# Moving the first half's gates, half-wise rounding, a feed-forward product and the token placement in a four-stage Flamingo block

**Profiler page.** The page is one execution under the profiler, slowest core; times in us unless marked ns, Lnnn a source line. Parts: engine busy times, 40 slices in busy tenths (PEclk is TensorE's granted clock), DMA queues, the critical chain, the costliest instruction groups (busy, mean ns, idle before and its releaser), DMA issues.

```text
span 657.2 us, 9281 instructions
## 1 busy us (share of the span) xinstructions
PE 596.5 (91%) x3603; PEld 393.2 (60%) x3603; DVE 327.0 (50%) x772; ACT 217.8 (33%) x508; POOL 71.0 (11%) x69
## 2 busy tenths in 40 slices
PE   6989999999979899999995489776699999999997
PEld 4755344444555778999994267445365555555653
DVE  3686766588746551212223567689624223221543
ACT  2543665656633363122114454381110000000100
POOL 0052000000017002232221000000100100000000
PEclk9999999999989969999998589687699999999999
DMA  8900000000016235999982000600443553330000
GB/s 204 331 13 17 1 1 1 2 2 2 2 33 205 71 126 185 335 332 347 341 308 67 0 0 6 220 0 1 135 138 96 188 206 96 97 96 1 0 26 25
DMA packets 25194, 69.93 MB, mean 106 GB/s; under 512 B 5142, under 2 KB 12918, under 8 KB 21318
## 3 DMA queue, kind: packets, MB, share of 16 engines
q1 hardware_dynamic: 21798, 58.16, 26.9%
q0 software_dynamic: 3360, 11.28, 4.9%
HBM read 64.62 MB, written 4.80 MB: 106 GB/s over the span
## 4 chain that ended last, share of the span: by engine, by line
PE 83%; DVE 8%; ACT 4%; DMA 2%; issue 1%; POOL 1%; SPq 0%; DVEq 0%; ACTq 0%; POOLq 0%
PE bank L1869 20%; PE bank L1457 12%; PE bank L1736 8%; PE bank L1749 7%; PE bank L1588 7%; PE bank L1905 7%; PE bank L1562 5%; PE bank L1606 3%; PE bank L1797 2%; PE bank L1531 2%; PE bank L1779 2%; PE bank L1594 1%; ACT region L1362 1%; PE bank L1800 1%; PE bank L1787 1%
## 5 line engine op out<-in xcount | busy, mean ns | idle before, releaser
L1869 PE MATMUL bank<-region,kvT 128*128 128x400 f32 x384 | 132.4, 506 | 0.3 <-DVE region L1080 0.3
L1869 PEld LDWEIGHTS bank<-region,kvT 128*128 128x128 f32 x384 | 73.4, 193 | 56.5 <-issue 3.4
L1086 DVE TENSOR_TENSOR region<-xT,stage 128x800 f32<-128x800 f32 x30 | 29.7, 991 | 73.7 <-PE bank L1869 73.5
L690 DVE TENSOR_REDUCE nmax<-bank 100x2 f32<-100x722 f32 x64 | 55.2, 904 | 16.4 <-PE bank L1562 15.9
L1736 PEld LDWEIGHTS bank<-stage,region 128*128 128x128 f32 x448 | 52.1, 192 | 1.4 <-issue 0.8
L1736 PE MATMUL bank<-stage,region 128*128 128x128 f32 x448 | 52.4, 275 | 0.5 <-ACT stage L1306 0.5
L1749 PE MATMUL bank<-region,stage 128*128 128x256 f32 x224 | 50.7, 379 | 0.0
L1749 PEld LDWEIGHTS bank<-region,stage 128*128 128x128 f32 x224 | 41.5, 190 | 5.1
L1905 PE MATMUL bank<-region,kvt 128*128 128x400 f32 x128 | 43.9, 500 | 0.0
L1588 PE MATMUL bank<-xT,kvt 64*121 64x400 f32 (+1 forms) x144 | 38.9, 543 | 1.5 <-ACT kvT L1285 0.6
L888 DVE TENSOR_SCALAR stage<-bank,stage 128x128 f32<-128x128 f32 x56 | 15.8, 344 | 48.8 <-PE bank L1736 48.8
(11 more groups left out here) (328 smaller groups left out, 903.6 us busy)
## 6 DMA issues: line engine op xcount, KB each, us to landing
region<-in_e_w SPq DMA_DIRECT2D x28, 1024.0 KB, 5.1
kvT<-in_p_qkv SPq DMA_DIRECT2D x32, 384.0 KB, 3.1
stage<-w_dram POOLq DMA_DIRECT2D x2, 1600.0 KB, 12.2
stage<-in_t_f SPq DMA_DIRECT2D x1, 2048.0 KB, 14.8
kvt<-in_p_o SPq DMA_DIRECT2D x1, 2048.0 KB, 9.5
stage<-in_e_b SPq DMA_DIRECT2D x14, 128.0 KB, 6.5
region<-in_ctxT SPq DMA_DIRECT2D x3, 541.5 KB, 14.5
stage<-w_dram POOLq DMA_DIRECT2D x1, 1200.0 KB, 9.1
```

Of the source, the lines that this page charges most:

```text
L690: dve.tensor_reduce(nmax[:, b % 2, at_h:at_h + 9:8], banks[0:N, bank:bank + 2, 0:M], AX.X, ALU.max, negate=True)\
L1086: dve.tensor_tensor(x_w[n % NW], xT[:, :, at_h], w_bc[h][:, None, e, :].to_broadcast([P, 2, HT]), ALU.mult).then_inc(S["xw_done"], 1)
L1869: ins = pe.matmul(psum[3 * h + j][:, 0:HT], p_w[n % NP][:, k, j * HE:(j + 1) * HE], x_w[n % NW][:, k, :], start=e == 0 and k == 0, stop=e ...
```

**Old kernel.**

| | us |
|---|---|
| median of 3 runs (658.64 to 660.91) | 660.27 |
| profiled execution, its own time | 658.99 |
| its span | 657.2 |
| PE busy | 596.5 (91%) |
| DVE busy | 327.0 (50%) |
| ACT busy | 217.8 (33%) |
| POOL busy | 71.0 (11%) |

**Computes.**

```python
x = x + tanh(g_xattn[0]) * cross_attention(ln(x), ctx)        # 16 heads, then relu(out @ W1 + b1) @ W2 + b2
x = x + tanh(g_ffn[0])   * top1_moe(ln(x))                    # 8 experts, 256 -> 1024 -> 256
x = x + tanh(g_xattn[1]) * bitnet_attention(ln(x), ctx)
x = x + tanh(g_ffn[1])   * expert_attention(ln(x))            # 16 experts' q, k, v, o

def bitnet_linear(x, W, b):            # ternary weights, int8 activations
    w_scale = max(mean(abs(W)), 1e-5)
    qW = sign(W) * (abs(W) > 0.5 * w_scale)
    i_scale = max(max(abs(x)), 1e-8) / 127    # one maximum over the whole tensor
    return round(x / i_scale) @ qW.T * (w_scale * i_scale) + b

# bitnet_attention: image = bitnet(bitnet(ctx, d2v), img)
fused = bitnet_linear(x, W_txt, b_txt)
for Wa, ba in ((W_att0, b_att0), (W_att1, b_att1)):
    kv = bitnet_linear(image, Wa, ba); k = concatenate([kv, kv])
    fused = fused + 0.1 * softmax(fused @ k.T / 16) @ k
h = relu(bitnet_linear(concatenate([fused, mean(image)]), W_f1, b_f1))
out = bitnet_linear(h, W_f2, b_f2)

# expert_attention: gates from cosine similarity
logits = normalise(x) @ normalise(sim) - sigmoid(gates)
mask = logits > 0, or the two largest where none is
w = softmax(relu(logits), over the mask)
q, k, v = sum_e w[e] * (x @ proj[e]);  o = softmax(q @ k.T / sqrt(128)) @ v
out = sum_e (w[e] * o) @ o_proj[e]
```

**Patch.** First attention: the seventh context layer is split around a score wave, the eighth comes behind the last one, and f2's ternary weights are made behind the split of the maxima. The first product of the feed-forward works by token halves; the first half's four parts are put into the last two turns of the loop, with their ScalarE eviction, and the second layer's first item comes before the wait for the last heads. Placement: the slot matrix is written and multiplied in two halves; five context layers, not six, precede the expert loop, and three follow it. Bitnet attention: the rounding is split by token halves, ScalarE scaling the second; the sum of the two text halves is formed in PSUM and evicted into fsum, the separate halves (fT) are evicted by VectorE. Its feed-forward: f1 by token halves; the bias of f2 is added to x beforehand, so that the residual is one operation an item. Last stage: VectorE rounds the first half, handles its residual and norm (two items on VectorE, two on ScalarE), rounds the rest between, then computes the first half's gates; the second half's residual and norm come behind the first weighed tokens. TensorE runs the second half's second product behind the first half's gate scores.

```diff
-            sp.wait_ge(S["pv_mm"], B)
+            sp.wait_ge(S["pv_mm"], 3)
             sp.dma_start(w_2, d["w_2"]).then_inc(S["w1_small_in"], 16)
...
             score_maxima(0, 1)
-            dve.wait_ge(S["sum_read"], 1)
-            thresholds(6, 7)
-            ternarise("f2")
...
             score_maxima(0, 2)
             score_maxima(0, 3)
             split_maxima(0)
+            dve.wait_ge(S["sum_read"], 1)
+            thresholds(6, 7)
+            ternarise("f2")
...
-            dve.tensor_tensor(at_slot, along_b(const("slot", N), SLOTS),
-                              r_s[:, :, None].to_broadcast([N, B, SLOTS]), ALU.is_equal).then_inc(S["placed"], 1)
+            for h in range(2):
+                bs = slice(4 * h, 4 * h + 4)
+                dve.tensor_tensor(at_slot[:, bs], const("slot", N)[:, None, :].to_broadcast([N, 4, SLOTS]),
+                                  r_s[:, bs, None].to_broadcast([N, 4, SLOTS]), ALU.is_equal).then_inc(S["placed"], 1)
...
-            scale_of(4, 12, ("txt",))
-            quantise(qx.rearrange("p k t -> p (k t)"), xT[:, :, :].rearrange("p k t -> p (k t)"), q_tmp, 12)\
-                .then_inc(S["quantised"], 1)
-            dve.wait_ge(S["txt_out"], 4)
-            dve.tensor_tensor(fsum, fT[:, 0, :], fT[:, 1, :], ALU.add).then_inc(S["fsum_done"], 1)
+            input_scale(4, 12)
+            dve.sem_inc(S["in_scale"], 1)
+            dve.tensor_scalar(half_of(q_tmp, 0), half_of(xT, 0), scol[:, 15:16], MAGIC, ALU.mult, ALU.add)
+            output_scale(12, ("txt",))
+            dve.tensor_scalar(half_of(qx, 0), half_of(q_tmp, 0), MAGIC, None, ALU.subtract)\
+                .then_inc(S["half_rounded"], 1)
+            dve.wait_ge(S["act_scaled"], 1)
+            dve.tensor_scalar(half_of(qx, 1), half_of(q_tmp, 1), MAGIC, MAGIC, ALU.add, ALU.subtract)\
+                .then_inc(S["half_rounded"], 1)
+
+            def text_out(n):
+                m, half = n % 2, n // 2
+                dve.wait_ge(S["txt_mm"], 2 + n + half)
+                dve.tensor_scalar(fT[:, m, half * HT:(half + 1) * HT], psum[TEXT_BANK[n]][:, 0:HT], scol[:, 42:43],
+                                  cols[:, 14 + m:15 + m], ALU.mult, ALU.add).then_inc(S["f_out"], 1)
...
+            dve.scalar_tensor_tensor(x[:, :, :], rows[0:N, None, 768:1024].to_broadcast([N, B, D]), tg[0:N, 1:2],
+                                     x[:, :, :], ALU.mult, ALU.add)
...
             def third_residual(h):
...
-                        link(dve.scalar_tensor_tensor(tmp256[:, b % 2, :], psum[b % 4][0:N, 0:D], scol[0:N, 46:47],
-                                                      rows[0:N, 768:1024], ALU.mult, ALU.add))
-                        dve.scalar_tensor_tensor(x[:, b, :], tmp256[:, b % 2, :], tg[0:N, 1:2], x[:, b, :],
+                        bank, at = RESULT[b]
+                        dve.wait_ge(S["f2_mm"], b + 1 if h == 0 else B)
+                        dve.scalar_tensor_tensor(x[:, b, :], psum[bank][0:N, at:at + D], scol[0:N, 28:29], x[:, b, :],
                                                  ALU.mult, ALU.add).then_inc(S["x3_done"], 1)
...
+            for m in range(8):
+                round_hidden(0, m)
+            round_hidden(1, 0)
             third_residual(0)
-            layernorm_half(0)
-            third_residual(1)
+            last_variance(0)
+            round_hidden(1, 1)
+            last_normalise(0)
+            for m in range(2, 8):
+                round_hidden(1, m)
+            token_norm(0)
             gate_logits(0)
             gate_second(0)
             gate_weights(0)
             weigh_tokens(0, 0)
             weigh_tokens(0, 1)
-            layernorm_half(1)
-            for e in range(2, E1):
+            third_residual(1)
+            last_variance(1)
+            weigh_tokens(0, 2)
+            last_normalise(1)
+            token_norm(1)
+            for e in range(3, E1):
                 weigh_tokens(0, e)
...
-            for b in range(6):
+            for b in range(5):
                 last_context_out(b)
...
-            for b in range(4, B):
-                project_context(b)
...
-                score_wave(0, b - 4)
+            project_context(4)
+            score_wave(0, 0)
+            project_context(5)
...
+            score_wave(0, 1)
+            project_keys(6)
+            score_wave(0, 2)
+            project_values(6)
+            score_wave(0, 3)
+            project_context(7)
...
+            def first_product(half, m):
+                at_h = slice(half * HT, (half + 1) * HT)
+                layer(psum[4 * half + m][:, 0:HT], lambda k: w_1[k][:, m * P:(m + 1) * P], lambda k: qT[:, k, at_h], 2, 2)\
+                    .then_inc(S["h0_mm"], 1)
+
+            def second_layer(b):
+                if b >= 4:
+                    pe.wait_ge(S["x1_done"], b - 3)
+                layer(psum[b % 4][0:N, 0:D], lambda k: h0T[:, k, b * N:(b + 1) * N],
+                      lambda k: w_2[:, k, :], 1, 4).then_inc(S["y0_mm"], 1)
+
             for n in range(B + 2):
...
+                if n == B:
+                    pe.wait_ge(S["ffn_in"], 32)
+                    pe.wait_ge(S["x_max"], 8 * B)
+                    first_product(0, 0)
+                if n == B + 1:
+                    first_product(0, 3)
                 for u in range(12):
...
+                    if u == 4 and n == B:
+                        first_product(0, 1)
                     if u in (4, 8) and 1 <= n <= B:
                         values(n - 1, u // 2 - 2)
...
+                if n == B:
+                    first_product(0, 2)
                 if 1 <= n <= B:
                     turn_values(n - 1)
...
+            pe.wait_ge(S["h0_out"], 4)
+            pe.wait_ge(S["w1_small_in"], 16)
+            second_layer(0)
             pe.wait_ge(S["o_out"], 2 * B)
-            pe.wait_ge(S["ffn_in"], 32)
-            for n in range(8):
...
+            for m in range(4):
+                first_product(1, m)
+            for b in range(1, B):
+                if b == 4:
+                    pe.wait_ge(S["h0_out"], 8)
+                second_layer(b)
                 if b == 6:
                     turn_tokens_half(2, 0)
...
-            for b in range(1, 4):
-                last_context_layer(b)
-            pe.wait_ge(S["placed"], 1)
+            last_context_layer(1)
+            last_context_layer(2)
+            last_context_keys(3)
             for b in range(B):
+                if b % 4 == 0:
+                    pe.wait_ge(S["placed"], b // 4 + 1)
                 ins = pe.matmul(psum[3][0:SLOTS, 0:2 * TILES], at_slot[:, b, :],
                                 at_tile[:, b].rearrange("p z t -> p (z t)"), start=b == 0, stop=b == B - 1)
             ins.then_inc(S["inverse_mm"], 1)
+            last_context_values(3)
             last_context_layer(4)
-            last_context_layer(5)
...
+            pe.wait_ge(S["half_rounded"], 1)
+            text(0, 3, (0, 1))
+            text(0, TEXT_BANK[0], (0,))
+            text(0, TEXT_BANK[1], (1,))
...
+            for b in range(4):
+                second_product(b)
             turn_half(0)
             gate_scores(0)
+            for b in range(4, B):
+                second_product(b)
             turn_weights(0)
```

More of the change, by code:

```diff
@@ L39 @@
 OWN = (0, 3, 6)
+SHARE = {2: 6, 3: 7}
 NP = 4
@@ L566, in half_shift, with last_variance @@
                 if h == 1:
-                    for b in (4, 5):
+                    for b in range(4, SHARE[k]):
                         dve.tensor_scalar(xn[:, b, :], x[:, b, :], mv[:, b, 0:1], rstd[:, b:b + 1],
                                           ALU.subtract, ALU.mult).then_inc(S["ln_out"], 1)
-            def layernorm_half(h):
+            def last_variance(h):
                 bs = slice(4 * h, 4 * h + 4)
@@ L991, in _, with round_hidden @@
             dve.tensor_reduce(scol[:, 20:21], umax[:, :], AX.X, ALU.max).then_inc(S["max_part"], 1)
-            scale_of(6, 20, ("f2",))
-            dve.sem_inc(S["h1_scale"], 1)
-            for h in range(2):
-                at_h = slice(h * HT, (h + 1) * HT)
[L996 to L1002, removed]
+            input_scale(6, 20)
+            dve.sem_inc(S["in_scale"], 1)
+            output_scale(20, ("f2",))
+            link(dve.tensor_scalar(scol[:, 28:29], scol[:, 46:47], tg[:, 1:2], None, ALU.mult))
+            def round_hidden(h, m):
+                at_h = slice(h * HT, (h + 1) * HT)
+                if m in OWN:
+                    link(dve.tensor_scalar(h1T[:, m, at_h], h1T[:, m, at_h], scol[:, 23:24], None, ALU.mult))
+                else:
+                    dve.wait_ge(S["act_scaled"], 2 + 5 * h + len([k for k in range(m + 1) if k not in OWN]))
+                dve.tensor_scalar(q1T[:, m, at_h], h1T[:, m, at_h], MAGIC, MAGIC, ALU.add, ALU.subtract)\
+                    .then_inc(S["q1_done"], 1)
             def third_residual(h):
@@ L1270, in _, with hidden_out @@
             act.wait_ge(S["txt_ready"], 1)
```

(72 more changed lines are left out.)

165 lines of the change are left out of this document (101 added, 64 removed).

**Predicted.** Where the change acts, TensorE was taken to stand still or wait on short serial VectorE and ScalarE work. Gains 2 + 5 + 1.5 + 2.5 + 4 = 15 us, less 1 for shifts: 660.3 - 14 = 646 us, range 639 to 653.

**After the run.** New time over old: 0.972, so faster.

The changed kernel takes 640.63 us (median of 4 executions, 639.65 to 642.87) against 660.15 us for the kernel before beside it; the ratio is 0.972 with a 95% interval of 0.970 to 0.9739. That is 19.5 us less. The prediction was 646 us with a range of 639 to 653.

A forecast was written before the change was run, and what follows sets the result against it.

The forecast's parts named there:

- the gates: Last stage: rounding the second half and adding its residual go behind the first half's gates; about 4 of 8 us return.
- some 8 us of work: First feed-forward: half the first product and an eighth of the second move into the attention loop's end; 5 us net.
- The rounding by halves and the fused sum: Text product and second feed-forward's first product start earlier, and VectorE's addition goes away; 2.5 us together.
- The placement: One context layer moves from before the expert loop to behind it, and the placement matrix is used by halves; 1.5 us.
- The context products: First attention: last maxima and their splitting run under the last context layer, placed behind the last score wave; about 2 us.
- The way to a slower kernel: Inserted products delay the heads' transposes, VectorE's late second residual starves the projections; 664 us, slower by over 0.3% at 0.04.

**Why the prediction was right, and where its terms were wrong.**

Direction and time were right: 646 us was forecast in a range of 639 to 653, and 640.63 us came. The forecast lies 5 us too high because terms were mis-sized, and one term, that of the gates, came out in size by luck: its mechanism was wrong.

- The main cause. Four parts of the first feed-forward's first product now run inside the end of the attention loop. With them put behind the loop again the kernel took 648.98 us: 8.35 of the 19.5 us. In the stage, from the loop's last score pair to the feed-forward's last residual, it is 6.8 us (38.33 to 31.54). The prediction moved some 8 us of work and counted 5 us net, as it expected the work to stretch the loop's end. That step failed: the four parts took 5.6 us there and stretched it by 0.3 us, as TensorE's waits in it fell from 3.7 to 0.5 us and its other products ran faster. The rest of the 8 us, one item of the second layer, gained nothing by its move: it starts at 195.49 us, while without the move TensorE starts its first product behind the loop at 195.18. Together with the order by halves, and what else of the change lies there (1.2 us), the stage became 8.0 us shorter than before the change (39.52 to 31.54). TensorE's clock gives at least 1.25 us of it: the granted clock was 0.82 and 0.59 around the loop's end without the products, 1.00 with them, and repeats whose result nobody reads, put in the same places with the real products behind the loop, shortened the stage by 1.25 us net of their own time. The remaining 5.5 us, from that kernel to the changed one (37.08 to 31.54), are the four parts, which no longer follow the loop. The prediction asked what the inserted work would delay, and not what it does to the clock of its neighbours (the 96 value products took 3.7 us without it and 2.2 us with it).
- The gates. The prediction gave 4 us to moving the second half's rounding and residual behind the first half's gates. The stage gave 4.3 us up to the first projection (3.26 and 1.08), but not by that move alone: with the old order put back the kernel took 641.42 us, 0.8 us more. Likewise with the residual in two operations and the new order, 641.04 us. Only without both it took 648.44 us. The stretch from the hidden layer's maximum to the first projection says the same: 28.64 us with both, 29.30 and 29.12 us with one of them, 34.88 us with neither (32.98 us before). The step that failed is that it priced the move alone and left the shorter residual out of the sum. Either of them frees VectorE's chain until something else ends last: in the new order TensorE's products, transposes and scores at the low clock (2.85 us for the scores at a granted clock of 0.50, 1.58 us at 1.00 in the old order, where the second half's products run right ahead of them). The norm shared with ScalarE stayed in all four of these kernels, so what it is worth is not shown.
- The rounding by halves and the fused sum: 2.5 us were forecast, and with both undone the kernel took 3.2 us more. The whole stretch from the last expert product to the first product of the bitnet feed-forward became 5.3 us shorter (74.33 to 69.03), so some 2 us come from what stayed in that run. By the trace 1.1 us of them are a square root that ScalarE now takes ahead of its copies; the prediction did not have it.
- The placement: 1.5 us were forecast, and the runs show no such gain. In the profiled execution the expert loop started 0.92 us earlier, and then lost 2.60 us: TensorE waited 2.0 us for the gathered tokens, and its first tile took 6.42 us at a granted clock of 0.59 against 3.83 us at 1.00 before. The prediction looked at the wait behind the loop and not at the one it opened ahead of it. The Trainium skill describes this under "HAM oscillation — how this bites in real kernels" of "TensorE: Matmul & The Clock Gate": a wait for a transfer, longer in its example than here, lets the clock drop between short bursts, so that the next burst starts slow. This trace agrees, with 6.42 against 3.83 us; the trace of the kernel with the products behind the attention loop does not, as the same tile took 3.83 us behind a wait of 2.1 us. Over the eight traces with five layers ahead of the loop the tile took from 3.83 to 6.76 us, so the 2.60 us are in part the draw of one execution. With six layers ahead the tile took 3.83 us and the kernel 642.99 us, 2.4 us more. Whether the layer behind the loop pays there stays open.
- The context products: 2 us were forecast, 1.3 us came. From the first scores (43.42 before, 43.65 after) to the loop's first score pair (65.79 and 64.71) the stretch fell from 22.37 to 21.06 us, and it is 21.05 or 21.06 in all nine traces of the changed kernel and its variants. The lead of 0.93 us at the last score pair says less, as the loop between the two pairs takes from 119.40 to 121.77 us in these traces.
- The way to a slower kernel, by which the inserted products would hold up the heads and VectorE's late residual would starve the projections, did not come: the second half's residual fits behind the first weighed tokens, and the first 36 projections took 12.33 us against 14.33 before. That difference is one of the clock, and differs from one kernel to the next with the same order (14.93 and 14.85 us in two of them); I count none of it to the change.

**What to carry to other kernels.**

Look for a chain of short waits of TensorE with independent work behind it, and put that work into the waits: the gain can exceed the waits, since the neighbours then run at the high clock as well. Here 5.6 us of products went into 3.7 us of waits and shortened the stage by 6.8 us. When two changes shorten the same chain, price them together and then each alone: here either was worth under 1 us beside the other, and both together 7.8 us. Before a layer is moved out of a place, ask what TensorE will then wait for there, and read the place in more than one trace: behind a wait of 2 us the next 32 products took 3.83 us in one kernel and over 6.4 us in five others.

**What the runs showed of the hardware.**

- TensorE work whose result nobody uses made the stage where it stands faster, by 1.25 us (38.33 to 37.08). The medians fell from 648.98 to 644.74 us, but the intervals overlap and the two profiled spans differ by 1.3 us only. Put elsewhere, into the wait for the gates' weights, the same idea did nothing (641.57 against 641.42 us): the repeats were over in 3.67 us, 3.02 us of idle time followed, and the next four transposes took 0.83 us, at the low clock (0.51 us at the high one).
- Executions of one kernel differ with the mean granted clock by more than most of the terms here: 643.21 us at 0.957 and 650.04 us at 0.943 for one of them. The first 36 projections took from 12.33 to 15.09 us over the ten traces, while the stage with the products in the loop took 31.53 or 31.54 us in seven. The Trainium skill says under "What's actually happening" of "TensorE: Matmul & The Clock Gate" that the number of slow matmuls at a start varies from run to run of the same kernel; these executions agree in kind.
- TensorE's transposes follow the clock as products do: eight of them took 1.90 us at a granted clock of 0.50 and 0.85 us at 1.00.
